# New PSUM banks, one-product rotation and joined norms in the local layers of an eight-core kernel

## The diff under test

- The two PSUM pairs are shared out anew: queries and keys in one (`qk`), scores, transposed probabilities and values in the other (`svp`). The output projection goes to `norm` in place of `ff`. The waits follow the banks.
- The rotation is one VectorE product with a table of two halves, into a tile of twice the width (`turned`); GpSimd adds the second half to the first with its inner halves swapped by the access pattern. The sine table is rolled by half a head on the host.
- The norms of queries and keys are made together, by one chain of three ScalarE instructions in place of two chains.
- The rotation table and the split input have two buffers each.
- The programs of TensorE, VectorE, ScalarE and GpSimd have a new order of stages with new lags.

```diff
+def turn_products(dve, out, x, tab):
+
+    wide = [P, PAIRS, 2, HD]
+    return dve.tensor_tensor(out, x.unsqueeze(2).broadcast_to(wide), tab.unsqueeze(1).broadcast_to(wide), ALU.mult)
+
+
+def add_turned(pool, turned):
+
+    a, b = (turned[:, :, k].rearrange("p h (s d) -> p h s d", s=2) for k in range(2))
+    return pool.tensor_tensor(a, a, b[:, :, ::-1], ALU.add)
...
 
-        qvp, ks = first["banks"][:, 0], first["banks"][:, 1]
+        qk, svp = first["banks"][:, 0], first["banks"][:, 1]
...
                 for h in BOTH:
-                    need(pool, v_rotq[h], at(n - 1))
-                    need(pool, v_rotk[h], kv(n - 1))
-                pool.tensor_tensor(tab[:], rope_sb[:, t], scales[:, :, l, :], ALU.mult).then_inc(g_tab, 1)
+                    need(pool, v_rotq[h], at(n - 2))
+                    need(pool, v_rotk[h], kv(n - 2))
+                pool.tensor_tensor(tab[:, n % 2], rope_sb[:, t], scales[:, :, l, :].unsqueeze(2).broadcast_to([P, 2, 2, HD]),
+                                   ALU.mult).then_inc(g_tab, 1)
...
             def add_q(n, h):
                 if n == 0:
                     return
                 pool.wait_ge(v_rotq[h], at(n))
-                pool.tensor_tensor(rot[:, 0, HEADS[h]], rot[:, 0, HEADS[h]], rot2[:, 0, HEADS[h]],
-                                   ALU.add).then_inc(g_addq[h], 1)
+                add_turned(pool, turned[:, 0, HEADS[h]]).then_inc(g_addq[h], 1)
...
             def normalize_q(n, h):
-                pool.wait_ge(a_nq, at(n))
+                pool.wait_ge(a_norm, kv(n))
...
-            run(((normalize_k, 1, 2, kv), (split_share, None, 2, kv), (add_q, 0, 1, at), (add_q, 1, 1, at),
-                 (add_k, 0, 1, kv), (normalize_q, 0, 1, at), (normalize_q, 1, 1, at), (normalize_k, 0, 1, kv),
-                 (add_k, 1, 1, kv), (table, None, 0, kv)))
+            run(((add_q, 0, 1, at), (table, None, 0, kv), (split_share, None, 2, kv), (add_k, 0, 1, kv),
+                 (normalize_q, 0, 1, at), (normalize_q, 1, 1, at), (normalize_k, 0, 1, kv), (add_k, 1, 1, kv),
+                 (normalize_k, 1, 1, kv), (add_q, 1, 0, at)))
...
                 for h in BOTH:
-                    need(dve, p_v[h], kv(n - 1))
-                    need(dve, p_k[h], kv(n - 1))
-                    need(dve, p_q[h], at(n - 1))
-                dve.tensor_copy(x_hi[:], XS[:, t * P:(t + 1) * P]).then_inc(v_xhi, 1)
+                    need(dve, p_v[h], kv(n - 2))
+                    need(dve, p_k[h], kv(n - 2))
+                    need(dve, p_q[h], at(n - 2))
+                dve.tensor_copy(x_hi[:, n % 2], XS[:, t * P:(t + 1) * P]).then_inc(v_xhi, 1)
...
-            def rotate(part, ps, h, done):
-                x3 = ps[:, h, :].rearrange("p (h d) -> p h d", d=HD)
-                hh = HD // 2
-                dve.tensor_tensor(rot[:, part, HEADS[h]], x3,
-                                  tab[:, 2 * part].unsqueeze(1).broadcast_to([P, PAIRS, HD]), ALU.mult)
-                for a, b in ((0, hh), (hh, 0)):
-                    last = dve.tensor_tensor(rot2[:, part, HEADS[h], a:a + hh], x3[:, :, b:b + hh],
-                                             tab[:, 2 * part + 1, a:a + hh].unsqueeze(1).broadcast_to([P, PAIRS, hh]),
-                                             ALU.mult)
-                last.then_inc(done, 1)
+            def rotate(n, part, h, done):
+                turn_products(dve, turned[:, part, HEADS[h]], qk[:, h, :].rearrange("p (h d) -> p h d", d=HD),
+                              tab[:, n % 2, part]).then_inc(done, 1)
...
 
-            run(((scale_y, None, 5, fed), (denominators, 0, 4, at), (gain_y, None, 5, fed), (rotate_k, 0, 3, kv),
-                 (denominators, 1, 4, at), (sum_k, 1, 3, kv), (divide, 0, 4, at), (gated, None, 5, fed),
-                 (divide, 1, 4, at), (sum_k, 0, 3, kv), (residual_x, None, 5, fed), (split_x_high, None, 2, kv),
-                 (split_x_low, None, 2, kv), (rotate_k, 1, 3, kv), (sum_q, 1, 2, at), (sum_q, 0, 2, at),
-                 (rotate_q, 0, 2, at), (residual_y, None, 4, at), (rotate_q, 1, 2, at), (maxima, 0, 3, at),
-                 (less_max, 0, 3, at), (maxima, 1, 3, at), (less_max, 1, 3, at)))
+            run(((divide, 1, 2, at), (residual_x, None, 3, fed), (split_x_high, None, 0, kv),
+                 (split_x_low, None, 0, kv), (rotate_k, 1, 1, kv), (sum_q, 0, 0, at), (rotate_q, 0, 0, at),
+                 (rotate_q, 1, 0, at), (residual_y, None, 2, at), (sum_q, 1, 0, at), (maxima, 0, 1, at),
+                 (less_max, 0, 1, at), (maxima, 1, 1, at), (less_max, 1, 1, at), (scale_y, None, 2, fed),
+                 (denominators, 0, 1, at), (gain_y, None, 2, fed), (rotate_k, 0, 0, kv), (sum_k, 1, 0, kv),
+                 (sum_k, 0, 0, kv), (denominators, 1, 1, at), (gated, None, 2, fed), (divide, 0, 1, at)))
...
-            def norms_q(n):
+            def norms(n):
+
+                parts = slice(1 if WORK[n] in KEYS_ONLY else 0, 2)
                 act.wait_ge(v_const, 4)
                 for h in BOTH:
                     act.wait_ge(v_ssq[h], at(n))
-                act.activation(clamped[:, 0], ssum[:, 0], ACT.Relu, bias=tiny[:, 0:1]).then_inc(a_clq, 1)
-                act.wait_ge(a_clq, at(n))
-                act.activation(lognorm[:, 0], clamped[:, 0], ACT.Ln, bias=tiny[:, 1:2]).then_inc(a_lnq, 1)
-                act.wait_ge(a_lnq, at(n))
+                    act.wait_ge(v_ssk[h], kv(n))
+                act.activation(clamped[:, parts], ssum[:, parts], ACT.Relu, bias=tiny[:, 0:1]).then_inc(a_clamp, 1)
+                act.wait_ge(a_clamp, kv(n))
+                act.activation(lognorm[:, parts], clamped[:, parts], ACT.Ln, bias=tiny[:, 1:2]).then_inc(a_lognorm, 1)
+                act.wait_ge(a_lognorm, kv(n))
                 for h in BOTH:
                     need(act, g_mulq[h], at(n - 1))
-                act.activation(rnorm[:, 0], lognorm[:, 0], ACT.Exp, scale=-0.5).then_inc(a_nq, 1)
...
+                act.activation(rnorm[:, parts], lognorm[:, parts], ACT.Exp, scale=-0.5).then_inc(a_norm, 1)
...
             act.activation(ot[:], norm[:, 0:OWN], ACT.Copy).then_inc(a_turned, 1)
-            run(((deviation, None, 3, fed), (square_k, 0, 1, kv), (exponentials, 1, 2, at), (save_pT, 0, 2, at),
-                 (square_k, 1, 1, kv), (save_pT, 1, 2, at), (gelu, None, 3, fed), (carry_keys, 1, 1, kv),
-                 (save_v, 1, 1, kv), (save_oT, 0, 2, at), (norms_k, None, 1, kv), (save_v, 0, 1, kv),
-                 (save_oT, 1, 2, at), (save_qT, 0, 1, at), (square_q, 1, 0, at), (square_q, 0, 0, at),
-                 (save_qT, 1, 1, at), (save_kT, 0, 1, kv), (high_weights, None, 1, kv), (save_kT, 1, 1, kv),
-                 (carry_keys, 0, 0, kv), (square_y, None, 2, fed), (norms_q, None, 0, at), (exponentials, 0, 1, at)))
+            run(((carry_keys, 1, 1, kv), (square_q, 0, 0, at), (save_qT, 0, 1, at), (save_v, 1, 1, kv),
+                 (square_q, 1, 0, at), (save_qT, 1, 1, at), (save_kT, 0, 1, kv), (save_kT, 1, 1, kv),
+                 (square_y, None, 2, fed), (high_weights, None, 1, kv), (exponentials, 0, 1, at),
+                 (deviation, None, 2, fed), (square_k, 0, 0, kv), (exponentials, 1, 1, at), (square_k, 1, 0, kv),
+                 (save_pT, 0, 1, at), (save_pT, 1, 1, at), (gelu, None, 2, fed), (norms, None, 0, kv),
+                 (carry_keys, 0, 0, kv), (save_v, 0, 0, kv), (save_oT, 0, 1, at), (save_oT, 1, 1, at)))
...
 
             def queries(n, h):
                 if n == 0:
                     return
-                need(pe, a_v[h], kv(n - 1))
-                project(qvp, 0, n, h).then_inc(p_q[h], 1)
+                pe.wait_ge(v_rotk[h], kv(n - 1))
+                if n == 1:
+                    pe.wait_ge(v_rotq[h], at(0))
+                project(qk, 0, n, h).then_inc(p_q[h], 1)
 
             def keys(n, h):
                 if n == 0:
                     return
-                need(pe, v_sub[h], at(n - 1))
-                need(pe, v_rotk[h], kv(n - 1))
-                project(ks, 1, n, h).then_inc(p_k[h], 1)
+                pe.wait_ge(v_rotq[h], at(n))
+                if WORK[n] in KEYS_ONLY:
+                    pe.wait_ge(v_rotk[h], kv(n - 1))
+                project(qk, 1, n, h).then_inc(p_k[h], 1)
 
             def values(n, h):
-                need(pe, v_rotq[h], at(n))
+                if n == 0:
+                    pe.wait_ge(v_rotk[h], 1)
                 need(pe, a_pT[h], at(n - 1))
-                project(qvp, 2, n, h).then_inc(p_v[h], 1)
+                need(pe, a_v[h], kv(n - 1))
+                project(svp, 2, n, h).then_inc(p_v[h], 1)
                 if (n, h) == (0, 0):
...
-                pe.wait_ge(v_rotk[h], kv(n))
+                pe.wait_ge(a_v[h], kv(n))
                 pe.wait_ge(v_const, 10)
                 m = mask_b[:, 0 if WORK[n][1] == LAST_BEFORE + 1 else 1, :].unsqueeze(1).broadcast_to([P, PAIRS, KEYS])
```

(92 more changed lines are left out.)

48 lines of the change are left out of this document (18 added, 30 removed).

## The program it belongs to

```python
def _layernorm(x, axis=-1, eps=1e-05): ...
# attention over all 2,048 rows: 16 heads of 8, softmax, output product (s below)
# local layers (DIM 128, DEPTH 6, HEADS 16, DIM_HEAD 64, WINDOW 32, DIM_INNER 341):
def shift_tokens(t):
    a, s = jnp.split(t, 2, -1)
    s = jnp.pad(s, ((0, 0), (1, 0), (0, 0)))[:, :-1]
    return jnp.concatenate([a, s], -1)
def l2norm(t):
    return t / jnp.maximum(jnp.linalg.norm(t, axis=-1, keepdims=True), 1e-12)
def rotate_half(x):
    x1, x2 = jnp.split(x, 2, -1)
    return jnp.concatenate([-x2, x1], -1)
def local_attention(q, k, v):
    # windows of 32 queries; keys and values of the same and of the window before
    sim = jnp.einsum('bhwie,bhwje->bhwij', bq, bk2) * QK_SCALE
    sim = jnp.where(mask, -jnp.finfo(sim.dtype).max, sim)
    attn = jax.nn.softmax(sim, -1)
    out = jnp.einsum('bhwij,bhwje->bhwie', attn, bv2)
    return out.reshape(b, h, n, d)
def attn_layer(x, Wqkv, qs, ksc, Wo):
    qkv = x @ Wqkv
    q, k, v = jnp.split(qkv, 3, -1)            # then 16 heads of 64
    q = l2norm(q) * qs
    k = l2norm(k) * ksc
    q = q * cos * scale + rotate_half(q) * sin * scale
    inv = 1.0 / scale
    k = k * cos * inv + rotate_half(k) * sin * inv
    out = local_attention(q, k, v)             # heads joined again
    return out @ Wo
def ffn_layer(x, g, bln, W1, b1, W2, b2):
    mu = x.mean(-1, keepdims=True)
    var = ((x - mu) ** 2).mean(-1, keepdims=True)
    xn = (x - mu) / jnp.sqrt(var + 1e-05) * g + bln
    hg = xn @ W1 + b1
    a, gate = jnp.split(hg, 2, -1)
    return a * jax.nn.gelu(gate, approximate=False) @ W2 + b2
for i in range(DEPTH):
    x = attn_layer(shift_tokens(x), Wqkv[i], q_scale[i], k_scale[i], Wo[i]) + x
    x = ffn_layer(shift_tokens(x), ln_g[i], ln_b[i], W1[i], b1[i], W2[i], b2[i]) + x

xn = _layernorm(x)                              # x: 1 x 2048 x 128
s = attention(xn)
x = x + s * silu(local_layers(xn))
```

## The kernel as it stood

| | |
|---|---|
| time, median of 3 runs | 531.97 us (529.32 to 532.96) |
| the profiled execution: span of the slowest core | 528.1 us (cores 525.1 to 528.1 us) |
| TensorE matmul, busy in the span | 477.8 us, 90% |
| ScalarE | 438.9 us, 83% |
| VectorE | 436.0 us, 83% |
| GpSimd | 264.9 us, 50% |

### Its profile

How to read it: one execution, slowest core, us unless ns; L and a number is a source line. 1 busy time by engine, 2 the same in 40 slices (tenths; PEclk the granted TensorE clock), 3 DMA queues, 4 the chain that set the end, 5 groups by cost and what they waited for, 6 DMA issues and landing times. The chain is left out here.

```text
span 528.1 us, 14157 instructions; the slowest of 8 cores (525.1 to 528.1 us)
## 1 busy us (share of the span) xinstructions
PE 477.8 (90%) x5058; PEld 351.7 (67%) x5058; DVE 436.0 (83%) x911; ACT 438.9 (83%) x900; POOL 264.9 (50%) x225
## 2 busy tenths in 40 slices
PE   0688999999979999999989789999999999999983
PEld 0454444455457887888877567777788888888762
DVE  5749589997669899899878788999999999999652
ACT  2752589988788998999979988989999999989763
POOL 5033001113367674668751878547667676747500
PEclk9998589999999999999999999999999999999998
DMA  5059601110033242124441143414225221522210
GB/s 149 1 105 282 249 1 41 42 41 1 2 83 95 75 113 81 51 72 120 116 142 31 40 123 90 162 38 121 69 70 191 81 71 30 149 80 72 54 39 10
DMA packets 24148, 44.65 MB, mean 85 GB/s; under 512 B 4752, under 2 KB 9120, under 8 KB 23696
## 3 DMA queue, kind: packets, MB, share of 16 engines
q1 hardware_dynamic: 22672, 41.89, 27.4%
q0 software_dynamic: 688, 1.41, 1.4%
q10 hardware_dynamic: 720, 0.46, 0.3%
HBM read 19.49 MB, written 0.13 MB: 37 GB/s over the span
## 5 line engine op out<-in xcount | busy, mean ns | idle before, releaser
L955 POOL TENSOR_TENSOR rotn<-rot,rnorm 128x512 f32<-128x512 f32 x82 | 85.0, 1047 | 44.7 <-ACT rnorm L1187 40.9
L523 DVE TENSOR_REDUCE part<-banks 128x2 f32<-128x1024 f32 x64 | 75.4, 1220 | 10.3 <-PE banks L684 9.8
L951 POOL TENSOR_TENSOR rot<-rot 128x512 f32<-128x512 f32 x40 | 51.1, 1279 | 63.3 <-DVE rot L1005 63.2
L629 ACT ACTIVATE prob<-ps_e 128x512 f32<-128x512 f32 x128 | 69.3, 597 | 8.6 <-PE ps_e L725 7.0
L1207 ACT ACTIVATE kT<-turns,halves 128x512 f32<-128x512 f32 x84 | 53.5, 696 | 9.6 <-PE turns L1266 8.5
L1277 PE MATMUL banks<-w_hi,x_hi 128*128 128x512 f32 x120 | 56.4, 470 | 4.2 <-issue 3.5
L1005 DVE TENSOR_TENSOR rot<-banks,tab 128x256 f32<-128x256 f32 x156 | 57.9, 411 | 0.0
L1002 DVE TENSOR_TENSOR rot<-banks,tab 128x512 f32<-128x512 f32 x78 | 53.2, 682 | 4.5 <-POOL tab L938 2.6
L1266 PE MATMUL turns<-ident,rotn 128*128 128x128 f32 x328 | 47.2, 276 | 7.5 <-POOL rotn L955 5.6
L944 POOL TENSOR_TENSOR rot<-rot 128x512 f32<-128x512 f32 x38 | 48.1, 1282 | 4.4 <-DVE rot L1005 4.4
L1277 PE MATMUL banks<-w_hi,x_lo 128*128 128x512 f32 x120 | 47.4, 395 | 0.0
(11 more groups left out here) (174 smaller groups left out, 1133.2 us busy)
## 6 DMA issues: line engine op xcount, KB each, us to landing
big<-big SPq DMA_DIRECT2D x120, 128.0 KB, 2.4
w_raw<-in_lqkv SPq DMA_DIRECT2D x18, 512.0 KB, 3.8
big<-big SPq DMA_DIRECT2D x80, 64.0 KB, 2.0
wo_sb<-in_lwo SPq DMA_DIRECT2D x6, 512.0 KB, 5.3
w_sb<-in_lw SPq DMA_DIRECT2D x6, 384.0 KB, 5.8
ks<-w_hi SPq DMA_DIRECT2D x8, 256.0 KB, 7.3
w_sb<-in_lw SPq DMA_DIRECT2D x6, 192.0 KB, 5.8
xin<-in_x_all SPq DMA_DIRECT2D x4, 256.0 KB, 7.6
```

The costliest lines, as they stand in the source:

```text
L523: dve.tensor_reduce(part[:, n % 2, i // CHUNK, :, i % CHUNK:i % CHUNK + 1], ps_s[:, u % SRING], AX.X, ALU.max).then_inc(v_max, 1)
L629: act.activation(prob[:, u % PSLOTS], ps_e[:, ESLOT["exp", u] % ERING], ACT.Exp, scale=GD ** -0.5).then_inc(a_exp, 1)
L951: pool.tensor_tensor(rot[:, 1, HEADS[h]], rot[:, 1, HEADS[h]], rot2[:, 1, HEADS[h]], ALU.add).then_inc(g_addk[h], 1)
L955: pool.tensor_tensor(rotn[:, part, HEADS[h]], rot[:, part, HEADS[h]], rnorm[:, part, HEADS[h]].unsqueeze(2).broadcast_to([P, PAIRS, HD]), ...
```

## Timing with the edit

Run time went up by 4.0%.

The changed kernel takes 551.29 us (548.82 to 553.04), the kernel before 530.64 us in the runs beside it: ratio 1.0397, interval 1.0346 to 1.0447, so 20.7 us slower. The profiled execution after spans 550.9 us on its slowest core, core 3; the other seven take 541.8 to 545.0 us, against 525.1 to 528.1 us before.

A forecast was written before the change was run, and what follows sets the result against it. TensorE was taken as the limit, with its matmuls unchanged, so only its 13.4 us of idle time could be won; about half back gave 532.0 - 6 = 526.0 us, 8 times in 10 between 517 and 534.

The forecast's parts named there:

- half of TensorE's idle time won back: TensorE between 200 and 500 us: about half of its 13.4 us idle time comes back, 6 us.
- Queries wait for the keys' sums, but this lies well ahead of their transposes: Joined norms: queries are normalized only after the keys' sums, yet well before TensorE transposes them; no loss was put on it.
- the sum: Whole kernel: 532.0 us less 6 us of TensorE's idle time gives 526.0 us.
- The rival that was named: TensorE's queries stall on split input and first rotated keys, 0.6 us in 20 rounds: 537 to 543 us; slower by over 1% 0.15.
- TensorE is the limit: Between 200 and 500 us TensorE is busy 286.6 of 300 us, ahead of ScalarE 274.4 and VectorE 266.7; no matmul goes.
- The length of the new product: VectorE's rotation becomes one product of 1,024 elements, taking about 1,220 ns.
- The saving on VectorE: Rotation as one product for three (682 ns, two of 411 ns): 284 ns less, 67 times, 19 us; not saved one for one.

## Looking back

### Why the prediction was wrong

It forecast 526.0 us (517 to 534), with half of TensorE's idle time won back; the kernel took 551.29 us, 20.7 us more than the kernel before, and between 200 and 500 us the idle time grew from 13.4 to 28.2 us.

- **Main cause.** The joined norms wait for the sums of the keys, so that GpSimd's products for queries and keys all begin at the end of the round, and there they hold up VectorE's split of the next input, on which TensorE's projections wait: 19.3 us at 15 places between 200 and 500 us, against 3.5 us before. With two chains of norms put back, and the queries' products moved up in GpSimd's order, the time fell from 551.3 to 542.6 us; with GpSimd held until the split was done, to 542.6 us, and the wait to 1.7 us; with both, to 536.1 us, 15.2 of the 20.7 us lost. With the stage orders of the kernel before, where the split's medians were as before, two chains instead of one took the time from 558.7 to 542.3 us: TensorE's wait for the norm products themselves fell from 25.1 to 2.0 us.
- **The step that failed first.** "Queries wait for the keys' sums, but this lies well ahead of their transposes" was argued from the order lists, without a look at when the old norms released GpSimd and at what else would meet the later products. The transposes themselves waited little in the changed kernel (2.4 us); what was overlooked is the split, which the later products hit. In the trace before, near 304 us, the queries' products ended 0.3 us ahead of the split; there was no room to move them back.
- **What the sum left out.** It took VectorE's instructions to keep their lengths. The split makes x_hi, a cast of the input, and x_lo, the input less x_hi. On the slowest core x_hi went from a median of 226 to 612 ns and x_lo from 293 to 1,030 ns, each drawn-out one ending about 0.1 us behind a product of GpSimd's. x_hi is a cast from SBUF to SBUF, x_lo has two inputs in SBUF. The rotation, which reads PSUM and one SBUF table, stayed at 1,208 to 1,225 ns, and the row sums of the softmax, which read one SBUF tile and write SBUF, at 673 to 678 ns. The Trainium skill, page "SBUF — State Buffer", section "Who interferes with whom", states that a VectorE copy or cast in a two-port mode contends with GpSimd, and so does one with two SBUF inputs while GpSimd reads SBUF, and that whoever issues first has the shared ports for its whole instruction while the other is blocked. The trace agrees: medians of 226 and 293 ns when GpSimd was held, 612 and 1,030 ns when not.
- **The rival that was named.** A stall of the queries, first in TensorE's round, on the split was the right place with the wrong size: 0.6 us in each of 20 rounds, put at 537 to 543 us in all (12 us more than 526 and 532 us are 538 and 544 us). It was 19.3 / 15 = 1.3 us; the medians of the split had grown by 0.39 + 0.74 = 1.1 us.
- **TensorE's clock.** Before, the stretch from 200 to 500 us ran at a granted clock of 1.00. After, on core 3, each of the four waits of 2.0 to 2.1 us ahead of the queries was followed by a lower one, as in these windows (length, PE, PEld, DVE, ACT, POOL busy, then granted clock):

```profile
340.00:344.00 4.00, 4.00 (x81) 3.39 (x79) 3.86 (x10) 3.91 (x8) 1.29 (x1) 1.00 0.92 342
344.00:348.00 4.00, 1.91 (x14) 1.52 (x13) 3.87 (x8) 2.81 (x7) 3.04 (x3) 1.00 0.16 57
348.00:352.00 4.00, 4.00 (x19) 3.48 (x20) 3.43 (x4) 2.71 (x5) 2.33 (x2) 0.67 0.06 15
352.00:356.00 4.00, 4.00 (x55) 3.48 (x54) 1.62 (x5) 2.53 (x4) 3.20 (x3) 0.90 0.55 149
```

  TensorE stands for 2.1 us, and then part of 8 us runs at 1.2 in place of 2.4 GHz: 4 x 0.33 + 4 x 0.10 = 1.7 us lost. The other three places have 0.82 and 0.75 (200 to 208 us), 0.92 and 0.65 (404 to 412 us) and 0.68 and 0.90 (464 to 472 us); the four lose 6.8 us. A pause of 2.2 us at another place, ahead of 306.19 us, was not followed by a lower clock. With the 15.8 us that the projections' wait grew by, this makes 22.6 of the 22.8 us between the profiled spans, 528.1 and 550.9 us: an estimate from two readings, as no run tested the clock by itself. That core 3 is 5.9 us longer than the next core does not come from the local layers alone: from 50 to 100 us, in the attention stage, its mean granted clock was 0.81, where core 7 of the same execution had 0.93 (and the slowest core before had 0.80).
- **What was right.** TensorE is the limit: the rotation alone, with 9.6 us less VectorE work in the whole execution, gave 0.5% (528.3 against 530.8 us), with TensorE busy for 286.4 of 300 us as before. The length of the new product was right as well, 1,215 ns for a forecast of 1,220.
- **A term of the wrong size.** The saving on VectorE, forecast as 284 ns for each rotation and 19 us in the stretch, added up the lengths of three products that overlapped. From start to end they took 1.34 us, so one product saves 0.13 us, and the 9.6 us of the rotation alone are 0.12 us for each of 82 rotations. In the full change the split took 15.1 us more than before between 200 and 500 us, and VectorE was busy for longer, 445.4 against 436.0 us.
- **What stays open.** 5.2 us of the run with two chains and hold (536.1 against 530.8 us). That run waits 10.6 us for exponentials that stand behind its queries' norms in ScalarE's list, so the banks and the rest of the orders were not priced in the new orders. In the old orders, banks and double buffers together cost some 16 us: with them, the rotation and two chains of norms the kernel took 13.4 us more than the kernel before (542.3 against 528.9 us), with the rotation alone 2.6 us less. There queries waited 16.8 us, between 200 and 500 us, for the rotation of keys in the same bank.

### What to carry to other kernels

Where TensorE is the limit and has little idle time, joining two short chains saves nothing and makes the earlier one as late as the later: look in the timeline at what the earlier result released, and how much room there was. Instructions of one engine can overlap at their ends, so a saving is read from starts, not from a sum of lengths: three products of 1,504 ns together took 1.34 us here. An instruction's length from the old trace holds only beside the old neighbours; for VectorE's casts and scalings from SBUF to SBUF, and its instructions with two SBUF inputs, look at what GpSimd will be doing at their new time. Where the engine's round opens with a matmul on fresh input, a growth of 1 us in that input comes back in every round.

### What was not expected of the hardware

Some VectorE instructions of 0.2 to 0.3 us (the cast x_hi, the difference x_lo, the gain of the normalization) were drawn out to about 0.1 us behind the end of GpSimd's current instruction, not slowed in proportion. The longest was the gain, which took 2.14 us beside GpSimd's 2.35 us split of weights, and 0.34 us, its median, at another place where GpSimd was within 0.1 us of its end:

```profile
303.70 2.35 POOL L928 TENSOR_TENSOR w_lo<-w_raw,w_hi 128x1024 fp32r<-128x1024 f32 x1
...
303.99 2.14 DVE L1088 TENSOR_SCALAR yn<-yn,gcol,bcol 128x128 f32<-128x128 f32 x1
...
338.74 0.34 DVE L1088 TENSOR_SCALAR yn<-yn,gcol,bcol 128x128 f32<-128x128 f32 x1
```
